# Mixture-of-experts plus attention layer: routed experts in 48 pairs of 128-slot half tiles, part of V earlier, scatters spread, weights laid out per partition

### Which function is being tuned?

```python
xn = _layernorm(x)
q, k, v = xn @ Wq.T, xn @ Wk.T, xn @ Wv.T             # split into 32 heads
z = q k^T / 8;  mask = strictly lower triangle
lom = where(mask, -softplus(z), 0)
s = suffix_sum(lom) - lom
att = where(mask, exp(log_sigmoid(z) + s), 0)
attn = (att @ v) @ Wo.T
# feed-forward
tw, ti = top_k(softmax(xn @ gate_w.T), 4);  tw = tw / tw.sum()
rg, ru = xn @ Rg.T, xn @ Ru.T
expert e: g = silu(rg @ Ug.T @ Cg.T); u = ru @ Uu.T @ Cu.T
          y += w_e * ((g * u) @ Rd.T @ Ud.T @ Cd.T)
shared:   the same form with inner width 2816, on every token
out = x + attn + y + shared
```

### Which lines change?

- Slots are padded to 128 per expert instead of 256. The 96 tiles are taken two at a time: 48 units of 256 slots, whose halves may belong to different experts, with six weight buffer sets (three pairs) in place of four lanes. Products with expert weights become two of 128 columns in place of one of 256.
- The gathers of up3 and gate/up weights are merged into one table row. Only the first pair's weights are fetched before the shared expert; the other four sets lie on the shared expert's buffers and are fetched once its last `zd` product is done.
- V tiles 0 to 8 run inside the normalisation loop, 9 to 15 before the shared expert, 16 to 31 along it, and 32 to 63 along the routed units.
- The 64 row scatters are each held back by a gate step of the shared expert, one per 1.25 steps, from one copy of the rows; before, there were two copies and the scatters were issued together.
- Weights that were loaded as strided column slices are laid out on the host so that each partition reads one contiguous run. V's weights have one buffer in place of two.
- Three buffers for output rows in the routed stage in place of two.

```diff
-MT = 256
-NM = 63
-NLANE, PERLANE = 4, 16
+MT = 128
+NM = 48
+NGRP = 3
+NSET, PERSET = 2 * NGRP, 16
+NTILE = NSET * PERSET
+NSLOT = NTILE * MT
+WROW = 3 * R + 2 * I
...
+    d["WqT"] = chunks(T(ins["L0_attn_Wq"]), 128); d["WkT"] = chunks(T(ins["L0_attn_Wk"]), 128)
+    d["WvT"] = chunks(T(ins["L0_attn_Wv"]), 512); d["WoT"] = chunks(T(ins["L0_attn_Wo"]), 512)
...
-GAP = 8
+GAP = 10
+NV0 = 16
+LNV = 9
...
-    first = start["M", 2]
-    for n in range(64 * 16 // 4):
-        put(first + n * 4 // 3, 4, ("V", n // 4, n % 4))
+    for n in range(64):
+        put(start["S", 3] - 1 + n * 3 // 8, 4, ("V", NV0 + n // 4, n % 4))
+    for n in range(128):
+        put(start["M", 0] - 1 + n * 9 // 4, 4, ("V", 2 * NV0 + n // 4, n % 4))
+    order = [("V", n, p) for n in range(LNV, LNV + 4) for p in range(4)] + [("ranks",)]
+    order += [("V", n, p) for n in range(LNV + 4, NV0) for p in range(4)]
...
+                    for c in range(width(u, s) // 256):
+                        for h in range(2):
+                            w0 = CGU + (2 * s + c) * 128
+                            mm = pe.matmul(gb[:, c * 256 + h * 128:c * 256 + h * 128 + 128], t_we[la + h][:, w0:w0 + 128],
+                                           t_zz[o % 2][:, h * 128:h * 128 + 128], start=True, stop=True)
...
+            if m >= NT + 1 - LNV:
+                for part in range(4):
+                    v_piece(m - (NT + 1 - LNV), part)
...
-        for k in range(2):
-            for m in range(NT):
-                scatter(k, m)
...
+                for m in range(8 * half, 8 * half + 8):
+                    g.wait_ge(s_gate, 1 + (16 * k + m) * 5 // 4)
+                    scatter(k, m)
...
+            if item[0] == "ring" and item[3] == ("S", 3) and item[2] == "zd":
+                g.wait_ge(s_ring, item[1] + 1)
                 for k in range(2):
-                    g.wait_ge(s_scat[k], 16 * NT)
...
+                    g.wait_ge(s_scat[k], 16 * 32)
+                for i in range(1, NGRP):
+                    for h in range(2):
+                        gather(t_we, "WeT", i, h, s_we)
+                for i in range(1, NGRP):
+                    for h in range(2):
+                        gather(t_cd, "CdT", i, h, s_cd)
...
-                g.dma_start(t_w[i][:].rearrange("p (c f) -> p c f", c=NHC),
-                            dr[name][:, hp * 128:(hp + 1) * 128].rearrange("(c p) f -> p c f", c=NHC)
-                            ).then_inc(s_w[i], 16)
+                g.dma_start(t_w[i][:], dr[name][hp * 128:(hp + 1) * 128, :]).then_inc(s_w[i], 16)
```

More of the change, by code:

```diff
@@ L62, in _prep_inputs @@
     d["c_iota"] = rows(e)
-    d["c_tile"] = rows(np.arange(64))
-    d["c_thr"] = rows(MT * np.arange(8))
+    d["c_tile"] = rows(np.arange(NTILE))
+    d["c_thr"] = rows(MT * np.arange(16))
     d["c_upto"] = rows((e[None, :] <= e[:, None]).astype(np.float32))
@@ L69, in _prep_inputs @@
                                        + p[:, None, None]).astype(np.float32).reshape(128, 64))
-    col = np.zeros((128, 3), np.float32)
+    col = np.zeros((128, 5), np.float32)
     col[:, 0] = p
     col[1:, 1] = E * R
-    col[:, 2] = 4 * S + p
+    for a in range(3):
+        col[:, 2 + a] = np.where(p % 4 == 0, 4 * S + 32 * a + p // 4, NOWHERE)
     d["c_col"] = col
@@ L156, in feed_forward_plan @@
                 put(last + dt, place, ("ring", "y", u, i))
-    first = start["M", 2]
-    for n in range(64 * 16 // 4):
-        put(first + n * 4 // 3, 4, ("V", n // 4, n % 4))
-    order, ring = [("low", 0, 0, 0, p) for p in range(4)] + [("ranks",)], 0
-    order += [("low", 1, 0, 1, p) for p in range(4)] + [("ring", 0, "zg", ("S", 0), 0), ("ring", 1, "zu", ("S", 0), 0)]
+    for n in range(64):
[4 more added lines that the diff above has]
+    order += [("V", n, p) for n in range(LNV + 4, NV0) for p in range(4)]
+    for i in range(2):
+        order += [("low", i, 0, i, p) for p in range(4)]
+    order += [("ring", 0, "zg", ("S", 0), 0), ("ring", 1, "zu", ("S", 0), 0)]
     ring = 2
@@ L224, in build_program @@
     t_iota = sb("iota", [128, E], F32, s_ff)
[L225 to L226 removed]
+    t_tile = sb("tile", [128, NTILE], F32, s_ff)
+    t_thr = sb("thr", [128, 16], F32, s_ff)
     t_dst = sb("dst", [128, 64], F32, s_ff)
[L228 removed]
+    t_col = sb("col", [128, 5], F32, s_ff)
     t_rdT = sb("rdT", [128, NIC * 128], BF16, s_ff)
@@ L234, in build_program @@
     t_pos = sb("pos", [128, 64], U32, s_ff)
-    t_widx = sb("widx", [128, 64], U32, s_ff)
-    t_rows = sb("rows", [128, NT * 2 * XW2], U32, s_ff)
+    t_widx = sb("widx", [128, NTILE], U32, s_ff)
     t_xt = [sb(f"xt{i}", [128, 2 * XW2], U32, s_ff) for i in range(6)]
     t_zin = sb("zin", [128, 512], BF16, s_ff)
+    t_rds = sb("rds", [128, 512], BF16, s_ff)
+    t_zd = [sb(f"zd{i}", [128, 512], BF16, s_ff) for i in range(2)]
+    t_vst = [sb(f"vst{i}", [128, 512], BF16, s_ff) for i in range(4)]
+    s_zr = ExitStack()
+    t_zrow = [sb(f"zrow{i}", [128, 4 * XW2], U32, s_zr) for i in range(4)]
+    s_zr.close()
     t_zz = [sb(f"zz{i}", [128, 1024], BF16, s_ff) for i in range(2)]
@@ L241, in build_program @@
     t_gu = [sb(f"gu{i}", [128, 512], BF16, s_ff) for i in range(4)]
[L242 to L246, removed]
-    t_yst = [sb(f"yst{i}", [128, H], F32, s_ff) for i in range(2)]
[L248 to L252, removed]
+    t_wv = sb("wv", [128, NHC * 512], BF16, s_ff)
+    t_yst = [sb(f"yst{i}", [128, H], F32, s_ff) for i in range(2)]
+    s_y2 = ExitStack()
+    t_yst.append(sb("yst2", [128, H], F32, s_y2))
+    s_y2.close()
+    t_oh = sb("oh", [128, 64 * E], BF16, s_ff)
+    t_big = sb("big", [128, 32 * E], F32, s_ff)
+    t_scd = t_oh
+    s_l = ExitStack()
+    t_we, t_cd = [], []
+    for i in range(0, NSET, 2):
+        t_we += [sb(f"we{i + h}", [128, WROW], BF16, s_l) for h in range(2)]
+        t_cd += [sb(f"cd{i + h}", [128, H], BF16, s_l) for h in range(2)]
+    s_l.close()
+    s_d = ExitStack()
+    t_tif = sb("tif", [128, 64], F32, s_d)
+    t_mask = sb("mask", [128, NT * E], BF16, s_d)
+    t_tcnt = sb("tcnt", [128, E], F32, s_d)
+    t_cum = sb("cum", [128, E], F32, s_d)
+    t_base = sb("base", [128, E], F32, s_d)
+    t_posall = sb("posall", [128, NT * E], F32, s_d)
+    t_posf = sb("posf", [128, 64], F32, s_d)
+    t_ej = sb("ej", [128, NTILE], F32, s_d)
+    t_same = sb("same", [128, NTILE], F32, s_d)
+    t_wi = sb("wi", [128, NTILE], F32, s_d)
+    t_wif = sb("wif", [128, NTILE], F32, s_d)
+    t_dl = sb("dl", [128, 64], F32, s_d)
+    t_ex = sb("ex", [128, 64], F32, s_d)
+    t_sum = sb("sum", [128, 2 * NT], F32, s_d)
+    s_d.close()
+    s_p = ExitStack()
+    t_x = t_yst
+    t_xn = [sb(f"xn{i}", [128, H], BF16, s_p) for i in range(2)]
+    t_rw = sb("rw", [128, NHC * 288], BF16, s_p)
+    t_st6 = [sb(f"st6_{i}", [128, 24], F32, s_p) for i in range(2)]
+    t_st = [sb(f"st{i}", [128, 8], F32, s_p) for i in range(2)]
+    s_p.close()
     s_sh = ExitStack()
+    t_two = sb("two", [128, 2 * WROW + 2 * H], BF16, s_sh)
+    t_rows = sb("rows", [128, NT * XW2], U32, s_sh)
     t_srgu = [sb(f"sr{i}", [128, NHC * 128], BF16, s_sh) for i in range(2)]
@@ L321, in build_program @@
     s_xt = [sem(f"slots_loaded{i}") for i in range(6)]
[L322 to L325, removed]
+    s_we = [sem(f"expert_loaded{i}") for i in range(NSET)]
+    s_cd = [sem(f"cd_loaded{i}") for i in range(NSET)]
+    s_wv = sem("wv_loaded")
+    s_scd = sem("shared_down_loaded")
     s_yst = [sem(f"y_stored{i}") for i in range(2)]
-    s_ysc = [sem(f"y_scattered{i}") for i in range(2)]
-    s_vst = [sem(f"v_stored{i}") for i in range(3)]
+    s_ysc = [sem(f"y_scattered{i}") for i in range(3)]
+    s_vst = [sem(f"v_stored{i}") for i in range(4)]
     s_w = [sem(f"w{n}_loaded") for n in "qk"]
@@ L428, in ordinal, with sets, v_copied, v_bank @@
         return UNITS.index(u)
-    def lane(i):
-        return i % NLANE, i // NLANE
+    def sets(i):
+        return 2 * (i % NGRP), i // NGRP
+    U3, CGU = 0, 3 * R
+    def v_copied(n):
+        return (s_vea, n + 1) if n < NV0 else (s_vev, n - NV0 + 1)
+    def v_bank(n):
+        return bank[4 + n % 4] if n < NV0 else bank[V_BANK]
     def width(u, s):
@@ L448, in feed_forward_done, with v_piece @@
             eng.wait_ge(s_yst[i], 16 * 8)
-            eng.wait_ge(s_ysc[i], 16 * NM)
         for i in range(3):
-            eng.wait_ge(s_vst[i], 16 * len(range(i, 64, 3)))
+            eng.wait_ge(s_ysc[i], 16 * len(range(i, 2 * NM, 3)))
+        for i in range(4):
+            eng.wait_ge(s_vst[i], 16 * 16)
     def tensor_program(pe):
+        def v_piece(n, part):
+            ft, m = divmod(n, 16)
+            if part == 0:
+                if m == 0:
+                    pe.wait_ge(s_wv, 16 * (ft + 1))
+                if 4 <= n < NV0:
+                    pe.wait_ge(*v_copied(n - 4))
+                if n == NV0:
+                    pe.wait_ge(s_lowe, 8)
+                if n > NV0:
+                    pe.wait_ge(*v_copied(n - 1))
+            for hc in range(4 * part, 4 * part + 4):
```

(127 more changed lines are left out.)

280 lines of the change are left out of this document (114 added, 166 removed).

### What does the profiler show before the change?

One profiled execution on the slowest core, in us unless ns is written; L12 is line 12 of the kernel. 1 busy time (PEld: TensorE's weight loads), 2 busy tenths in 40 slices (PEclk: granted clock), 3 DMA queues, 4 the chain that ended last, 5 costly groups with the idle time before them and its releaser, 6 DMA issues.

```text
span 3155.0 us, 46151 instructions; the slowest of 8 cores (3037.4 to 3155.0 us)
## 1 busy us (share of the span) xinstructions
PE 2278.7 (72%) x11844; PEld 944.6 (30%) x11844; DVE 1935.2 (61%) x3889; ACT 1826.3 (58%) x2479; POOL 529.4 (17%) x547
## 2 busy tenths in 40 slices
PE   3614858878687877557777777777777777766998
PEld 2401324444344444212222222222222222221443
DVE  3602635544344544238888888888888888888010
ACT  3502635545455555337877777877778777787000
POOL 2071023333333333200000000000000000000000
PEclk8857989989899999789999999999999999986999
DMA  9624375676864566496345453254442355431344
GB/s 196 203 62 87 154 181 126 160 159 164 186 160 117 158 143 168 62 112 102 45 79 87 81 85 52 46 87 87 81 78 46 58 87 87 81 61 20 59 76 80
DMA packets 225081, 328.29 MB, mean 104 GB/s; under 512 B 138377, under 2 KB 185782, under 8 KB 200208
## 3 DMA queue, kind: packets, MB, share of 16 engines
q0 software_dynamic: 155984, 258.09, 43.9%
q1 hardware_dynamic: 68848, 67.25, 7.1%
HBM read 365.78 MB, written 270.73 MB: 202 GB/s over the span
## 4 chain that ended last, share of the span: by engine, by line
PE 35%; DVE 27%; issue 16%; DMA 10%; ACT 8%; another core or an unknown queue 3%; DVEq 1%; ACTq 0%; POOL 0%; POOLq 0%; SPq 0%; PEldq 0%
DMA scr_y<-yst,xt 6%; PE pq L627 5%; PE po L611 5%; PE zp L721 4%; PE pL L721 4%; PE zp L598 3%; PE po L680 3%; ACT y L812 2%; PE pL L655 2%; PE pq L554 2%; DMA wq<-WqT 2%; PE zp L534 2%; PE zp L643 2%; PE pL L540 2%
## 5 line engine op out<-in xcount | busy, mean ns | idle before, releaser
L999 DVE TENSOR_TENSOR gu<-g,pL 128x512 bf16<-128x512 bf16 x466 | 302.1, 650 | 552.8 <-ACT g L768 338.9
L768 ACT ACTIVATE g<-zp 128x512 bf16<-128x512 f32 x466 | 260.8, 566 | 314.4 <-PE zp L534 178.9
L864 ACT ACTIVATE yst<-zp,xt 128x512 f32<-128x512 f32 x378 | 259.0, 689 | 251.7 <-PE zp L598 146.1
L812 ACT ACTIVATE y<-pL 128x1024 bf16<-128x1024 f32 (+1 forms) x320 | 300.6, 940 | 156.6 <-PE pL L655 154.8
L805 ACT ACTIVATE sp<-sp 128x1024 bf16<-128x1024 bf16 (+1 forms) x320 | 311.0, 972 | 67.2 <-DVE sp L1053 64.8
L627 PE MATMUL pq<-xnF,wq 128*128 128x512 bf16 x1024 | 293.2, 419 | 56.5 <-DMA wq<-WqT 42.0
L611 PE MATMUL po<-wv,xnF 128*128 128x512 bf16 x1024 | 280.4, 399 | 61.8 <-DMA wv<-WvT 22.2
L598 PE MATMUL zp<-cd,zd 128*128 128x512 bf16 x504 | 198.9, 395 | 102.8 <-ACT yst L864 67.5
L627 PE MATMUL pq<-xnF,wk 128*128 128x512 bf16 x1024 | 260.3, 381 | 3.5 <-ACT k L789 2.5
L643 PE MATMUL zp<-q,k 64*128 64x512 bf16 (+1 forms) x1280 | 192.4, 379 | 42.0 <-PE pL L655 12.2
L655 PE MATMUL pL<-sp,tri 128*128 128x512 bf16 (+1 forms) x640 | 189.8, 380 | 12.3 <-ACT sp L805 12.3
(11 more groups left out here) (200 smaller groups left out, 4408.4 us busy)
## 6 DMA issues: line engine op xcount, KB each, us to landing
out<-scr_y POOLq DMA_DIRECT2D x64, 1024.0 KB, 18.9
x<-x SPq DMA_DIRECT2D x16, 1024.0 KB, 5.7
out<-yst SPq DMA_DIRECT2D x16, 1024.0 KB, 3.8
out<-x POOLq DMA_DIRECT2D x16, 1024.0 KB, 36.0
out<-ost POOLq DMA_DIRECT2D x16, 1024.0 KB, 8.4
scr_slots<-zrow SPq DMA_DIRECT2D x32, 260.0 KB, 8.1
wv<-WvT POOLq DMA_DIRECT2D x4, 2048.0 KB, 22.5
scr_v<-vst SPq DMA_DIRECT2D x64, 128.0 KB
```

Source lines behind the costliest of these rows:

```text
L768: act.activation(t_g[n % 4][:, 0:W], bank[G_BANK[n % 2]][:, 0:W], AF.Silu).then_inc(s_g, 1)
L812: act.activation(t_y[k % 2][:].rearrange("p (t q) -> p t q", t=2)[:, :, c0:], pair_L.rearrange("p (t q) -> p t q", t=2)[:, :, c0:], AF.Exp ...
L864: eng.activation(dst, bank[b], AF.Copy, scale=wt).then_inc(s_ringa, 1)
L999: v.tensor_tensor(t_gu[k % 4][:, 0:W], t_g[k % 4][:, 0:W], bank[U_BANK[k % 2]][:, 0:W], op=ALU.mult).then_inc(s_gu, 1)
```

### What were the times without the change?

| | |
|---|---|
| median of three runs | 3135.87 us |
| profiled execution, span | 3155.0 us on core 5 (cores 3037.4 to 3155.0) |
| TensorE busy (PE) | 2278.7 us, 72% |
| VectorE busy (DVE) | 1935.2 us, 61% |
| ScalarE busy (ACT) | 1826.3 us, 58% |
| GpSimd busy (POOL) | 529.4 us, 17% |
| DMA moved | 328.29 MB, 225081 packets |
| TensorE busy in 200 to 300 us | 22.98 of 100 us |
| TensorE busy in 500 to 600 us | 82.99 of 100 us |
| TensorE busy in 1300 to 1400 us | 44.45 of 100 us |

### What did the forecast say?

The routed stage was taken as bound by TensorE's order of work and the handovers around it. The terms summed as 3136 - 70 - 212 - 30 = 2824 us, range 2730 to 2950.

### Did it help?

Change in run time: -3.8%.

The changed kernel took 3007.72 us (median of four runs, 2981.23 to 3016.1) beside 3152.05 us for the kernel before. The ratio is 0.9618 with a 95% interval of 0.9554 to 0.9683: faster, by 3.8%. The forecast was 2824 us with a range from 2730 to 2950, so the direction was right and the size was less than half of what was forecast. The ratio is formed from undisturbed runs (3003.58 and 3011.85 us here); in the other two one die ran at a lower granted clock.

The account below looks back on a forecast made before the run.

Parts of the forecast that it names:

- The routed stage, forecast 212 us shorter: Routed stage: 63 units taking 884 us become 48 at 14.0 us each, 672 us, which saves 212 us.
- 14.0 us for each unit as before: Routed stage: the same weights and output rows must pass in less time, so 14.0 us per unit is taken again.
- a pair of 128-column products costs what one of 256 did: Expert products: 0.207 us busy for 256 columns, 0.096 us for 128, so two halves cost what one did.
- The rival of a stage bound by weight traffic: Routed stage: two experts per unit, 19 us each, 48 units 912 us; kernel near 3210 us; slower given 0.03.
- The better case of 12.5 us: Routed stage: with 12.5 us of work left per unit and three output buffers, 48 units would take 600 us.
- The front, forecast 70 us earlier: Before the routed stage: first routed tile about 70 us earlier, after paying some 25 us for later expert weights.
- the 139 us of V's first 32 tiles: Ahead of and along the shared expert: 512 matmuls at 0.272 us, partly filling the hole, partly lengthening its surroundings.
- The hole: Early shared expert: pauses of 19 to 23 us from 151.6 to 282.8 us, about 131 us, while GpSimd issues 64 scatters.
- wait in a queue behind the scatters: Early shared expert: what the engines wait for queues behind 64 back-to-back scatters; the change spreads them over 80 gate steps.
- Weights fetched only when the shared expert ends, forecast 25 us: Before the first routed tile: expert weights fetched only at the shared expert's end cost some 25 us.
- Attention, forecast 30 us from weights laid out per partition: Start of attention: 45.2 us of waiting for a Wk or Wq column slice; per-partition layout brings it about 30 us sooner.

### Why was the prediction right on the routed stage and wrong on the front?

The main cause of the measured gain is that the routed stage passes 48 units instead of 63. Putting 15 units back, empty of rows and with the DMA traffic unchanged, lengthened that stage by 154 us on the mean and brought the kernel to 3147.89 us, level with the kernel before. The main cause of the shortfall is that tiles 16 to 31 of the projection V were put into the last unit of the shared expert, where they fill TensorE: with only those tiles moved back into the routed stage the kernel took 2924.33 us instead of 3007.72.

- **The routed stage, forecast 212 us shorter: right in kind, and near in size partly by luck.** On the slowest cores it went from 898.2 to 692.5 us, 205.7 less; on the mean of the cores it was 254 less. Core 1, the slowest after, took 692.5 us here and 628.8 in an execution of the kernel with only the first slots loaded earlier. The forecast had taken 14.0 us for each unit as before, and a unit took 692.5 / 47 = 14.7 us on the slowest core and 13.4 on the mean. That a pair of 128-column products costs what one of 256 did was right as well (0.212 against 0.211 us). The rival of a stage bound by weight traffic, with units of 19 us, is ruled out: a unit took 13.4 us, and 15 more units with the same traffic made the stage longer. The better case of 12.5 us nearly came true on one core (12.7). Of the 254 us on the mean, 154 are the units. V is the next part: 32 of its tiles left the stage, and moving 16 back cost 22 us there, so I estimate 44 for all. What is left, some 55 us, falls to the third output buffer and what else changed, and wasn't taken apart. A hint is that the wait for the output scatters, 20.1% of the chain in the routed stage before, is not among the twelve largest shares after.
- **The front, forecast 70 us earlier: wrong, this is the step that failed.** The first routed result came 52.8 us later on the slowest core and 85 us later on the mean. The term that was mis-sized is V ahead of the routed stage. The forecast let the 139 us of V's first 32 tiles "partly fill the hole and partly lengthen what surrounds it"; a hole of 131 us less 25 for later weights and a net 70 leave 36 us for the lengthening. Measured, it was 96. Half of these tiles stand in the last shared unit, past the hole, where TensorE was busy 86% of the time, mostly with them; that unit took 79.0 us on the slowest core, and 22.8 before (+56). Moved back, the tiles gave 83 us in front and cost 22 us behind. The other half stands ahead of the shared expert: the chain of waits there is mostly V's products, and the first shared product came at 188.0 us instead of 148.5 (+40).
- **The hole (about 131 us early in the shared expert, in which ScalarE and VectorE stand in pauses of some 20 us): right in what sets it off, wrong in its worth.** Issuing the 64 row scatters together again brought pauses back, of up to 22 us on two cores and up to 11 on two others, and made the second and third shared units 43 to 47 us longer together on these four cores. That the engines wait in a queue behind the scatters, as the forecast read it, isn't shown. And before, only cores 4 to 7 had the hole; cores 0 to 3 had their first shared result at 189 to 215 us, against 278 to 296. The forecast read one core, the slowest, and took its 131 us for the kernel's. Nor was this stretch empty: between 187 and 278 us TensorE made 29 products on that core. The slowest of cores 0 to 3 took 3104.1 us in that execution, so closing the hole alone could have brought the kernel no more than 51 us of its 3155.0. On the cores that had it, the first shared result came 60 us earlier, after what V cost ahead of it.
- **Weights fetched only when the shared expert ends, forecast 25 us: too small.** The distance from the last shared to the first routed result rose from 19 to 60 us on the slowest cores, 40 us more. DMA is at 0.92 of its time there. Loading the first slots ahead of those weights won 11 us of it and left the rest to other waits; with V's 16 tiles moved back, and with them a load of 2 MB, it was 18 us shorter.
- **Attention, forecast 30 us from weights laid out per partition: nothing.** The two first waits for Wq and Wk fell from 58.5 to 46.4 us, but from the last routed result to the end the slowest core took 1857 us before and after. The layout alone gave a ratio of 0.9982 (0.9929 to 1.0035). What was wrong is the idea that the column slices arrive late for being cut small: around these waits 13277 packets moved at 112 GB/s before and 4040 at 111 GB/s with the layout alone. The loads stand there beside 12 MB of others. The Trainium skill, "DMA: Bandwidth & Descriptors", section "Specifications", gives 512 bytes as the smallest transfer at line rate. By that rule the slices should have gained from the new layout, as 12537 of the 13277 packets were under 512 bytes before, and 2893 of 4040 with it; the trace doesn't bear it out here, and it decides.

Forecast on the terms: -70 - 212 - 30 = -312. Measured on the slowest cores: +53 - 206 - 0 = -153. Of the 159 us between them 123 are the front, 30 attention and 6 the routed stage.

### What carries over to other kernels?

Filling a hole with independent work pays only if the work stands in the hole: read the busy share of the filler's engine in the very window where the order puts it (86% in the last shared unit, 68% in the routed stage), and leave it where the engine waits. A stage in which every unit does the same products, whatever rows it holds, is paid by the unit, even by an empty one (10.3 us here against 13.4 for a full one), so cutting padding helps as long as the narrower products cost no more. A pause that the slowest core shows has to be looked for on all cores before it is priced: here half of them hadn't got it. And one core's stage in one execution is a weak number: core 1's routed stage took 693 us in one trace and 629 in another whose edit lay outside it.

### What did the runs show of the hardware that I had not expected?

A run of 64 indirect scatters, issued 1.25 to 1.29 us apart, came with pauses of about 20 us on ScalarE and VectorE on the four cores of one die only, while the other die's cores had the same scatters and no pause without a cause above 15 us. This can be seen from the same instruction on cores 0 and 5 of the kernel before (count, duration, first and last start):

```profile
L1008 DVE CAST rds<-pq x67: 411/413/690, 189.3 to 1182.7; 128x256 bf16<-128x256 f32 x63, 128x512 bf16<-128x512 f32 x4
```

```profile
L1008 DVE CAST rds<-pq x67: 411/414/690, 296.3 to 1297.9; 128x256 bf16<-128x256 f32 x63, 128x512 bf16<-128x512 f32 x4
```

In the kernel before it was cores 4 to 7, with the layout changed alone cores 0 to 3, and with the scatters of the changed kernel issued together again cores 0 to 3 (two of them with shorter pauses, up to 11 us); the four kernels traced with scatters held to the steps of the shared expert had none above 11 us on any core from 150 to 400 us. In two of the pauses of core 5 (165 to 187 and 212 to 232 us) DMA moved 55 and 53 GB/s at 0.16 and 0.15 of its time, so it isn't bandwidth that was short. What the engines waited for isn't shown; the records name it "issue" or another queue. The Trainium skill, "Runtime: NRT & Kernel Launch", section "Instruction fetch mechanics", states that each engine's instruction memory is refilled in blocks of 16 KiB by a DMA queue of its own. A refill held up behind the scatters would be one explanation. The packets that the profile records on instruction queues speak against one refill for each pause. These are core 5, 150 to 285 us, and core 0, 155 to 245 us, of the kernel before:

```profile
q14 instruction: 2, 0.02, 0.1%
```

```profile
q8 instruction: 3, 0.05, 0.2%
q14 instruction: 5, 0.04, 0.2%
```

On core 5 none lies between 163 and 284 us, while ScalarE came out of four pauses there (at 186.6, 208.6, 232.3 and 252.5 us). Whether these two queues hold the instructions of ScalarE and VectorE isn't shown, so the cause stays open.
